# Another order of the side work inside an attention turn

## What was changed

Only the slots in which side work is done are changed, in every engine's list and in W_PLAN with them. The second slot (w = 1) has no side product on psW any more. The transposes of x go from slots 0 and 1 to slots 2 and 3, both transposes of the tail group's rows to slot 3, both halves of the queries to slot 4, the first values to slot 5. VectorE computes the gates of a group and the destinations of its rows in slot 3 of the following turn (before: the gates in slot 7 of the same turn, the destinations in slot 1 of the following one), the two best experts in slot 4, the statistics of x in slot 5 and their moments in slot 6. On the DMA queue the maxima of slot 2 are sent before the load of x.

```diff
         W_PLAN = (
-            (("next", "k", 0), ("next", "xT", 0)),
-            (("next", "xT", 1),),
-            (("next", "k", 1), ("tail", "x2T", 0)),
-            (("tail", "x2T", 1), ("tail", "logits", 0)),
-            (("next", "q", 0), ("next", "v", 0)),
-            (("next", "q", 1),),
+            (("next", "k", 0),),
+            (),
+            (("next", "k", 1), ("next", "xT", 0)),
+            (("tail", "x2T", 0), ("tail", "x2T", 1), ("next", "xT", 1), ("tail", "logits", 0)),
+            (("next", "q", 0), ("next", "q", 1)),
+            (("next", "v", 0),),
             (("tail", "ranks", 0), ("next", "v", 1)),
             (("after", "cT", 0), ("after", "cT", 1)),
         )
# DMA queue of SyncE
                     load_ctx(t + 2)
+                if max_batch(t, 2) is not None:
+                    less_max(max_batch(t, 2))
                 if 1 <= t + 2 < NG:
                     load_x(t + 2)
-                if max_batch(t, 2) is not None:
-                    less_max(max_batch(t, 2))
# ScalarE
                     if w == 0 and has_ahead:
                         keys_out(ahead, 0)
-                        x_out(ahead, 0)
-                    if w == 1 and has_ahead:
-                        x_out(ahead, 1)
...
                     if w == 2 and has_ahead:
                         keys_out(ahead, 1)
-                    if w == 2 and has_tail:
+                        x_out(ahead, 0)
+                    if w == 3 and has_tail:
                         x2_out(tail, 0)
-                    if w == 3 and has_tail:
                         x2_out(tail, 1)
+                    if w == 3 and has_ahead:
+                        x_out(ahead, 1)
...
                     if w == 4 and has_ahead:
                         queries_out(ahead, 0)
+                        queries_out(ahead, 1)
+                    if w == 5 and has_ahead:
                         values_out(ahead, 0)
-                    if w == 5 and has_ahead:
-                        queries_out(ahead, 1)
# VectorE
-                    if w == 1 and 0 <= tail - 1 < NG:
-                        destinations(tail - 1)
                     if w == 1 and tail == NG - KEPT:
                         kept_counts()
+                    if w == 3 and 0 <= tail - 1 < NG:
+                        gates(tail - 1)
+                        destinations(tail - 1)
+                    if w == 3 and has_tail:
+                        logits_out(tail)
                     if w == 3 and t == NG:
                         early_table()
-                    if w == 3 and has_tail:
-                        logits_out(tail)
-                    if w == 4 and has_after:
-                        statistics(after, range(G // 2))
+                    if w == 4 and has_tail:
+                        two_best(tail)
+                    if w == 5 and has_tail:
+                        picked(tail)
                     if w == 5 and has_after:
-                        statistics(after, range(G // 2, G))
+                        statistics(after, range(G))
+                    if w == 6 and has_after:
                         moments(after)
-                    if w == 5 and has_tail:
-                        two_best(tail)
-                        picked(tail)
...
-                    if w == 7 and has_tail:
-                        gates(tail)
 
             residual(NB - 1)
             statistics2(NB - 1)
             moments2(LAST)
+            gates(LAST - 1)
             destinations(LAST - 1)
# TensorE
                     if w == 3 and has_tail:
-                        x1_transposed(tail, 1)
+                        x1_transposed(tail, 0)
                     if pv_batch(t, w) is not None:
                         values_weighted(pv_batch(t, w))
                     if w == 0 and has_ahead:
...
                         keys(ahead, 0)
-                        x_transposed(ahead, 0)
-                    if w == 1 and has_ahead:
-                        x_transposed(ahead, 1)
                     if w == 2 and has_ahead:
                         keys(ahead, 1)
-                    if w == 2 and has_tail:
-                        x1_transposed(tail, 0)
+                        x_transposed(ahead, 0)
+                    if w == 3 and has_tail:
+                        x1_transposed(tail, 1)
                     if w == 4 and has_ahead:
                         queries(ahead, 0)
+                        queries(ahead, 1)
+                    if w == 5 and has_ahead:
                         values(ahead, 0)
-                    if w == 5 and has_ahead:
-                        queries(ahead, 1)
...
                         project(t, w, proj_batch(t, w))
+                    if w == 3 and has_ahead:
+                        x_transposed(ahead, 1)
                     if w == 3 and has_tail:
                         router(tail)
```

## The program it belongs to

```python
# _layernorm(x) has no weights; N_HEAD = 16, E = 8, K = 2, H = 512
q = split_heads(_layernorm(x) @ Wq + bq); k, v = split_heads(ctx @ Wkv + bkv)
w = softmax(q @ k.T / sqrt(16) + attention_mask)
x = x + tanh(g_xattn[0]) * (merge_heads(w @ v) @ Wp + bp)
xn = _layernorm(x)
probs = softmax((xn @ Wg + bg) / 5.0)
vals, idx = top_k(probs, 2)
gates = mask / (sum(mask) + 1e-9)          # mask: the two best probs in their places
h = gelu(xn @ W1[e] + b1[e]); out = h @ W2[e] + b2[e]
x = x + tanh(g_ffn[0]) * sum_e(gates[e] * out[e])
```

## Where the time went without the edit

| | us |
|---|---|
| median of 3 runs | 1074.06 (1073.36 to 1077.55) |
| profiled execution, its own time | 1071.04 |
| its span | 1069.3 |
| TensorE busy (PE) | 1005.8 (94%) |
| VectorE busy (DVE) | 781.1 (73%) |
| ScalarE busy (ACT) | 624.7 (58%) |
| GpSimd busy (POOL) | 583.6 (55%) |
| granted TensorE clock, mean | 0.977 |

### Profiler output for the unedited kernel

The page is one execution under the profiler, slowest core; times in us unless marked ns, Lnnn a source line. Parts: engine busy times, 40 slices in busy tenths (PEclk is TensorE's granted clock), DMA queues, the critical chain, the costliest instruction groups (busy, mean ns, idle before and its releaser), DMA issues.

```text
span 1069.3 us, 32439 instructions
## 1 busy us (share of the span) xinstructions
PE 1005.8 (94%) x11469; PEld 853.0 (80%) x11470; DVE 781.1 (73%) x2000; ACT 624.7 (58%) x1190; POOL 583.6 (55%) x453
## 2 busy tenths in 40 slices
PE   2899999999999999999989797999999999999993
PEld 1567777777777777777767697999999999999993
DVE  0257778887789777887778777777777777777772
ACT  1355555545555455554544585677777777777771
POOL 7324456556565555445442357655666566566654
PEclk9999999999999999999988899999999999999997
DMA  5444455545564454535363347554554555554543
GB/s 124 120 117 100 101 167 170 141 112 162 159 171 101 118 147 140 147 85 139 101 186 123 121 76 190 95 88 83 97 84 81 97 85 85 92 86 83 99 72 40
DMA packets 115581, 122.56 MB, mean 115 GB/s; under 512 B 22416, under 2 KB 100880, under 8 KB 115472
## 3 DMA queue, kind: packets, MB, share of 16 engines
q1 hardware_dynamic: 84048, 83.82, 30.2%
q0 software_dynamic: 26592, 36.46, 19.2%
q10 hardware_dynamic: 4832, 0.79, 0.4%
HBM read 56.12 MB, written 47.60 MB: 97 GB/s over the span
## 4 chain that ended last, share of the span: by engine, by line
PE 81%; DVE 7%; DMA 4%; issue 3%; SPq 2%; ACTq 1%; POOL 1%; DVEq 1%; ACT 0%; POOLq 0%
PE psX L1325 16%; PE psP L1339 16%; PE psX L1183 11%; PE psW L1270 5%; PE psP L1206 5%; PE psW L1263 5%; PE psP L1227 5%; PE psW L1279 5%; DMA out<-y,xt 3%; PE psW L1288 3%; PE psW L1310 2%; SPq L397 2%; PE psP L1219 2%; PE psW L1249 2%; PE psX L1190 2%
## 5 line engine op out<-in xcount | busy, mean ns | idle before, releaser
L605 POOL DMA_INDIRECT out<-y,xt x142 | 265.6, 1870 | 170.0 <-DMA out<-y,xt 131.5
L644 ACT ACTIVATE pT<-psX 128x1024 f32<-128x1024 f32 x128 | 130.9, 1023 | 142.1 <-PE psX L1190 142.1
L814 DVE TENSOR_REDUCE nm<-psX 128x8 f32<-128x1024 f32 x128 | 156.5, 1222 | 55.9 <-PE psX L1183 53.0
L715 ACT ACTIVATE hT<-psX,b1s 128x256 f32<-128x256 f32 x284 | 135.4, 477 | 104.6 <-PE psX L1325 104.5
L1325 PE MATMUL psX<-xe_hi,w1s_hi 128*128 128x256 f32 x568 | 162.6, 286 | 12.5 <-DVE xe_lo L1013 10.1
L1339 PE MATMUL psP<-w_hi,h_hi 128*128 x568 | 164.4, 289 | 0.0
L1325 PE MATMUL psX<-xe_hi,w1s_lo 128*128 128x256 f32 x568 | 162.0, 285 | 0.0
L1325 PE MATMUL psX<-xe_lo,w1s_hi 128*128 128x256 f32 x568 | 162.0, 285 | 0.0
L560 POOL DMA_INDIRECT routed_rows<-rows,dest_no x128 | 126.9, 991 | 64.2 <-issue 34.6
L1339 PE MATMUL psP<-w_lo,h_hi 128*128 x568 | 158.9, 280 | 0.0
L1339 PE MATMUL psP<-w_hi,h_lo 128*128 x568 | 158.5, 279 | 0.0
(11 more groups left out here) (181 smaller groups left out, 2112.6 us busy)
## 6 DMA issues: line engine op xcount, KB each, us to landing
xt<-routed_rows SPq DMA_DIRECT2D x71, 272.0 KB, 2.9
cg<-in_ctx SPq DMA_DIRECT2D x16, 512.0 KB
xg<-in_x SPq DMA_DIRECT2D x16, 512.0 KB
k_a<-k_d SPq DMA_DIRECT2D x128, 64.0 KB, 2.4
q_a<-q_d SPq DMA_DIRECT2D x128, 64.0 KB, 2.5
xr<-in_x SPq DMA_DIRECT2D x16, 512.0 KB
out<-xr SPq DMA_DIRECT2D x16, 512.0 KB
q_a<-m_sb SPq DMA_DIRECT2D x256, 2.0 KB
```

The source lines that it names most:

```text
L605: pool.indirect_dma_start(out, bass.IndirectOffsetOnAxis(ap=xt[:, k, a_, ID:ID + 1].bitcast(U32), axis=0), y[:, k % 2, a_, :], None, compu ...
L644: act.activation(pT[:, s % 3].rearrange("p i j k -> p (i j k)"), psT.rearrange("p i n -> p (i n)"), ACT.Exp).then_inc(p_rdy, 1)
L715: act.activation(hT[:, m], h, ACT.Gelu, bias=b1s[:, k % 2, m:m + 1])
L814: dve.tensor_reduce(nm[:, n % 2, 0:NH].rearrange("p (j i) -> p i j", i=STRIPS)[:, 2 * hf:2 * (hf + 1)], psS.rearrange("p i (j k) -> p i j ...
```

## On the chip

Slower: a run takes 3.4% more time than it did.

| | before | after |
|---|---|---|
| median us | 1073.71 (1067.33 to 1077.55, 4 runs) | 1109.88 (1102.39 to 1113.68, 4 runs) |
| profiled execution / span | 1071.04 / 1069.3 | 1102.39 / 1100.4 |
| TensorE busy | 1005.8 (94%) | 1016.4 (92%) |
| VectorE busy | 781.1 | 800.8 |
| GpSimd busy | 583.6 | 580.7 |

The ratio is 1.0345, 95% interval 1.0302 to 1.0387: the new order is slower by 36 us. The profiled execution after is the shortest of its four; its span is 31.1 us longer than the one before, and that is the difference the traces can explain.

A forecast was written before the change was run, and what follows sets the result against it. The prediction took TensorE to set the pace in the attention turns, so a turn could only give up PE's idle time. It summed 1074.1 - 5 + 5 + 1.5 to about 1075.5 us, range 1067 to 1086.

The forecast's parts named there:

- TensorE sets the pace, and its side work can change slots at no price: Attention turns: PE fills 32.89 of 33 us, so moved transposes, queries and statistics change the time by 0.
- The gates leave GpSimd's subtraction of 2.36 us: Turns splitting the second weights: gates moved to the fourth slot no longer meet GpSimd's subtraction; 0.6 us in 8 turns, 5 less.
- Beyond that gain the moves cost nothing in the turns: Attention turns: the other moves only change places between slots that PE fills anyway; 0 us.
- The strongest way to a slower end: Second slots: GpSimd's subtraction, 5 to 7 us later, meets VectorE's normalisation; 2 us in 8 turns, about 1091 us; no chance given.
- The last turn costs 5 us: Last turn: the early table of tiles stands behind logits that wait for the router, delaying the first expert tile; 5 us more.
- 1.5 for the gates at its end: Gates of the group before last, now behind the last residual, add about 1.5 us.

## Looking back

### Why the prediction was wrong

**What was measured.** The new order takes 1109.9 us against 1073.7, a ratio of 1.0345 (1.0302 to 1.0387). The forecast was 1075.5 us, range 1067 to 1086.

**The main cause.** VectorE's destinations moved from the second to the fourth slot of a turn. GpSimd scatters rows to them, goes through its list in order, and so begins its addition of the output bias to x (2.37 us, 128 x 1024) some 7 us later in the turn (in turn 11 at 24.6 us in place of 17.4), just as VectorE ends the choice of experts in the sixth slot. While this one GpSimd operation runs, VectorE's small operation does not get through: 3.04 us in place of 0.20, or 1.9 to 2.2 us in place of 0.16 for a cast, each ending within 0.1 us of GpSimd's end. This happened in each of turns 4 to 14. The residual behind it (the sum with x that frees the bank of the projection) is late, TensorE idles up to 1.8 us before the transpose of the maxima, and its clock often falls to 0.5 of full speed for a while. Over turns 2 to 14 the seventh slot alone takes 67.5 us in place of 43.9. With the addition cut to one of 256 columns (the rest of the bias is then missing from the result) and nothing else changed the kernel took 1079.9 us; with the addition whole but placed before the scatters 1081.5; split in four pieces at the same place 1084.4. With the old order and only gates and destinations late it took 1102.5, so the order of TensorE's side work is not needed for the loss. The Trainium skill, SBUF — State Buffer, section Who interferes with whom, says that VectorE and GpSimd share a pair of ports under an exclusive lock held for a whole instruction, and that the loser is blocked, not slowed. By that rule VectorE would come free at the end of the GpSimd operation that runs. The trace agrees for the whole addition (VectorE free at 342.91, GpSimd's end at 342.85) and, with the addition in four pieces, for three operations of turn 7 that took 0.64 to 0.79 us each; in turn 8 of that kernel VectorE came free after 0.77 us, 0.6 us before the recorded end of the piece.

**Step by step.**

- *TensorE sets the pace, and its side work can change slots at no price.* Right for TensorE. An undisturbed turn takes 33.30 us in the kernel before, and also in the new order once the addition is cut to a column (turn 10).
- *The gates leave GpSimd's subtraction of 2.36 us (the split of an expert's weights) and win 0.6 us in each of 8 turns, 5 us.* Right in sum. With only gates and destinations moved, the first slots of turns 2 to 9 lost 33.3 - 28.1 = 5.2 us, all of it in seven of them, 0.7 us each.
- *Beyond that gain the moves cost nothing in the turns.* This is the step that failed: turns 2 to 14 took 472.3 us in place of 442.0, and 23.6 of these 30.3 us more are in the seventh slots. The sum priced what TensorE's slots hold and put at nothing what the late destinations drag along on GpSimd: eight scatters and, behind them, the bias addition. The trace before the change already showed that this addition can hold VectorE up: a logits operation of the last but one turn took 2.88 us beside it in place of 0.19.
- *The strongest way to a slower end: GpSimd's work comes 5 to 7 us later, its subtraction meets VectorE's normalisation, 2 us in 8 turns, 1091 us.* The shift and the mechanism were right and the collision happened, but it was the small one. In the new order it came in five turns. With the addition cut to a column it came in all eight: the normalisation takes 1.80 us beside the subtraction in place of 0.42, and the second slot 4.1 us in place of 3.16, so about 0.9 us in 8 turns, 7 us. The large collision was with the other long GpSimd operation, the bias addition, which runs in every turn. I took its time from the list of one GpSimd operation only, and had not laid all of them, shifted, over VectorE's list.
- *The last turn costs 5 us, since the table waits for the router's logits, and 1.5 for the gates at its end.* The turn from the moments of the last but one group to those of the last took 36.9 us in place of 28.4, so there is a loss. With the addition before the scatters, putting the table ahead of the logits again gave only 2.2 us back. The turn before the last became 7.1 us shorter (26.8 in place of 33.9), which hides most of it in the sum. The second expert tile followed the first by 9.7 us in place of 8.2 (8.2 again with gates and destinations put back), as the 1.5 us for the gates said; but the expert phase as a whole was 2.9 us longer, and in the profiled executions of all six kernels with late gates 1.7 to 3.6 us longer, against 0.2 us shorter with gates and destinations put back. So the 1.5 us was too little.

**The sum.** In the profiled executions, measured between the moments of successive groups: start to turn 2 -3.3 us, turns 2 to 14 +30.1, the next turn -7.1, the last +8.4, the expert phase +2.9; together 31.0 of 31.1 us.

**The clock is part of the price, and follows the stall.** The seventh slot of one turn took 6.32 us: 3.38 undisturbed, 1.80 of idle and 1.09 because eight matmuls then ran at a granted clock of 0.60 on average. In turns 2 to 14 the clock stood at 1.2 GHz for 37.5 us, against 10.2 before the change; with the addition before the scatters it was 10.2 again, with the old order and late gates 41.0. Moving one GpSimd operation gave the clock of before back, so the extra low clock is here a consequence and not a second cause. The two shares can be estimated: in these turns TensorE was idle for 22.3 us in place of 5.7, which is 16.6 us, and 27.3 us more at half the clock lose at most 13.7; together 30.3, the whole loss of these turns.

**What stays open.** With the addition cut to a column the kernel is still about 9 us slower than the kernel before, measured beside it (1079.9 against 1071.0 us, ratio 1.0088, 1.0059 to 1.0117). With the addition whole but before the scatters, the profiled execution is 7.3 us longer than the one before: start to turn 2 -3.4 us, turns 2 to 14 +5.2, the next turn -4.8, the last +7.5, the expert phase +2.8. Of the 7.5 us in the last turn (35.9 against 28.4) the place of the table explains 2.2. The clock stood at 1.2 GHz for 17.1 us of that turn in place of 6.8; what this costs, and what comes first, was not separated.

### What to carry to other kernels

When a producer is moved in one engine's list, shift everything that waits for it in the other engines' lists by the same amount and look at what their long operations then meet. Here an addition that nothing waited for in that turn cost some 30 us, because it kept VectorE from a 0.2 us operation in front of a residual that TensorE waits for. A long GpSimd operation that reads and writes SBUF belongs where VectorE has slack or reads PSUM; failing that, in pieces: four quarters at the same bad place brought the kernel from 1109.9 to 1084.4 us.

Putting back the part that set off a loss need not mend it: gates and destinations in their old slots inside the new order gave 1111.8 us, as the addition then met the logits in five turns. The cause could be read from the trace (which VectorE operation is far longer than its median, and which GpSimd operation ends with it), not from the time.

### What the runs showed of the hardware that was not expected

- VectorE operations with one tensor input in SBUF are held as well: the cast of 128x8 indices (2.10 us in place of 0.16), here beside the addition,

```profile
377.24 2.37 POOL L553 TENSOR_TENSOR xr<-xr,bp_row 128x1024 f32<-128x1024 f32 x1
377.55 2.10 DVE L891 CAST topf<-topi 128x8 f32<-128x8 uint32 x1
```

and a scaling of 128x4 (2.34 us in place of 0.23). Not every such operation is: statistics over one 128x256 tensor in SBUF took 0.40 to 0.43 us beside the addition, whole or in pieces, as elsewhere. What tells the two apart was not tested.
- The held operation can begin before the GpSimd operation in the records: 0.62 us before it (339.87 against 340.49) for one of 0.20 us, and 0.42 us before it (297.13 against 297.55) for one of 0.19 us. Either would have ended before GpSimd's recorded start. So VectorE seems to be kept out from before that start. A scatter ran there until 340.47, but two VectorE operations beside its first part took 0.21 and 0.18 us and were not held. The Trainium skill, Perfetto Trace Analysis, section GPSIMD Engine Instruction, warns that such spans are unreliable. For the whole addition the ends agree here within 0.1 us and the starts do not; with the addition in pieces, one end was off by 0.6 us too.
- The row maxima, which read PSUM, run beside the same addition at full speed. This is from the kernel before, where the addition runs from 321.73 to 324.10:

```profile
321.85 1.21 DVE L814 TENSOR_REDUCE nm<-psX 128x8 f32<-128x1024 f32 x1
```
